# GpSimd's diagonal scale tiles wait for the ratio of the two softmax sums instead of for the reciprocals

## The chip, the cores and the metric

One Trainium2 chip, all eight cores. Each core runs the same program on its own rows: the batch has four sequences of 256 tokens, and two cores share a sequence. Both compute the whole attention of their sequence, and each finishes 128 of its tokens. Nothing is exchanged between cores. The metric is the device time of the slowest core in microseconds (us).

## The reference

One decoder layer in three steps, each on a layer-normed input with a residual: differential attention, a token-routed product with context matrices, and a mixture of experts with a shared expert. The change lies in the attention, which for each of 16 heads (4 groups of 4 heads share keys and values) is

```
a1 = softmax(q1 k1^T * scale + causal mask)      # 256 x 256
a2 = softmax(q2 k2^T * scale + causal mask)
diff = a1 - lam * a2
out  = diff @ v                                  # then a group norm and @ Wo
```

The output after the third step is x of shape (4, 256, 256).

## The kernel before, in words

**The attention's tiles.** The 256 tokens are two blocks of 128 queries, called t = 0 and t = 1. Block 0 sees 128 keys, block 1 sees 256. Heads go in groups g = 0 to 3 of four. A unit u = 2g + l is one of the two softmaxes of a group. For each unit and block TensorE writes the scores (`scores`, L1156, with the mask added by L1153), VectorE takes the negated row maxima (`maxima`, L767, tile nmax), and ScalarE takes the exponentials into `probs` with their row sums into `sums` (`exps`, L524).

**Folding the two softmaxes.** With s1 and s2 the row sums of the two softmaxes, the kernel forms e1 + ratio * e2 from the unnormed exponentials, where ratio = (1/s2) * (-lam) * s1, and scales the rows by 1/s1 later. So `ratios(g, t)` on VectorE issues two small instructions: the reciprocals of the eight sums (L773, tile inv, semaphore a_inv) and then the ratio of the four heads (L775, `scalar_tensor_tensor` with two inputs in SBUF, 128x4, semaphore a_ratio).

**The difference** for t = 1 is done on VectorE in `difference(g, 1)`: a wait for a_ratio, a one-element copy (`apart`, L676, tile passed), and four `scalar_tensor_tensor` of 128x256 (L784, tile probs), one a head. For t = 0 and g = 0 to 2 it is done on GpSimd in `difference(g)`: a multiplication by the ratio (L398) and an addition (L401), both 128x512. For t = 0 and g = 3 VectorE does it, in four instructions of 128x128 (also L784).

**The scale tiles.** Row scaling by 1/s1 is folded into the transpose of the probabilities: TensorE multiplies them by a diagonal matrix whose diagonal holds 1/s1 (`transpose`, L1178). GpSimd builds these matrices as identity times inv, in `scale(g, t)` (L390, tile scale_t): one instruction of 128x512 for four heads, and for the last group and block four of 128x128, one a head.

**The order on each engine is written out by hand.** GpSimd: scale(0,0), difference(0), then for each g: scale(g,1), own_tokens(g-1) (L407 twice, L410 once), the routing masks once at g = 2 (L421, L424), scale(g+1,0), difference(g+1) while g+1 is at most 2. VectorE: for each g: ratios(g,1), difference(g,1), the maxima of unit 2g+3, a copy of a transposed block out of PSUM (L793), ratios(g+1,0), then for g+1 = 2 group statistics (L806, L816), and the maxima of unit 2g+4, block 0 and block 1. TensorE waits for the difference of block 1 before it transposes the two blocks of keys that belong to it (16 matmul records in a group), and VectorE's next copies wait for those transposes. What follows the attention (group norm, output projection, routed product, experts) starts from the last group's transposes.

Of the kernel before, what the change touches and what calls it, by code (L numbers as in the profile page):

```python
# [67 lines left out]
def build(nc, a, out):  # L68
    ctx = ExitStack()
    with ctx:  # L70
# [3 lines left out]
        def sem(name):  # L74
            return ctx.enter_context(nc.semaphore(name))
# [59 lines left out]
        with ExitStack() as attention:  # L135
# [47 lines left out]
        a_s, a_max, a_exp, a_inv, a_ratio, a_diff, a_scale = (  # L183
            [sem("a_%s%d" % (n, t)) for t in range(NT)] for n in ("s", "max", "exp", "inv", "ratio", "diff", "scale"))
# [152 lines left out]
        def _(pool):  # L337
# [42 lines left out]

            def scale(g, t):

                pool.wait_ge(a_inv[t], g + 1)
                if g > 0:
                    pool.wait_ge(a_tr, 3 * g if t == 1 else 3 * g - 2)

                whole = slice(0, REP),
                for hs in (slice(h, h + 1) for h in range(REP)) if g == NG - 1 and t == 1 else whole:
                    n = hs.stop - hs.start
                    pool.tensor_tensor(scale_t[:, t, hs, :], ident.unsqueeze(1).to_broadcast([P, n, P]),  # L390
                                       inv[:, g % 2, t, 0, hs].unsqueeze(2).to_broadcast([P, n, P]), ALU.mult
                                       ).then_inc(a_scale[t], 1)
# [10 lines left out]
            def own_tokens(g):  # L403
# [6 lines left out]
                pool.tensor_tensor(own[:, g, :], own_part[:, g, 0, :], own_part[:, g, 1, :], ALU.add).then_inc(g_own, 1)  # L410

            scale(0, 0)
            difference(0)
            for g in range(NG):
                scale(g, 1)
                if g > 0:
                    own_tokens(g - 1)
                if g == NG - 2:

                    pool.wait_ge(t_reached, E1 + 1)  # L420
                    pool.tensor_tensor(routed[:, 1:E1 - 1, :], reached[:, 0:E1 - 2, :], reached[:, 1:, :], ALU.subtract  # L421
                                       ).then_inc(t_routed, 1)
                    pool.wait_ge(t_routed, 1)
                    pool.tensor_tensor(half_routed[:, :, :].rearrange("p e t -> p (e t)"), routed[:, :, :].rearrange("p e t -> p (e t)"),  # L424
                                       const[:, C_PLUS_HALF:C_PLUS_HALF + 1].to_broadcast([P, E1 * P]), ALU.mult
                                       ).then_inc(t_routed, 1)
                if g + 1 < NG:
                    scale(g + 1, 0)
                if g + 2 < NG:
                    difference(g + 1)  # L430
# [1091 lines left out]
```

## Time and profile before

| | us |
|---|---|
| median of 3 runs (lowest, highest) | 110.83 (110.16, 110.83) |
| the profiled execution, its own time | 109.43 |
| its span, slowest core (core 2) | 107.6 |
| spans of the eight cores | 105.8 to 107.6 |
| busy in the span of core 2: TensorE matmul, VectorE, ScalarE, GpSimd | 85.3, 90.8, 61.7, 55.3 |

The span runs from the first to the last instruction of a core. The profiled execution's own time holds its span and 1.8 us around it. Busy time counts an instruction from its issue to its end, so an instruction that is held up after its issue counts as busy for the whole of it. PE is TensorE, DVE is VectorE, ACT is ScalarE, POOL is GpSimd.

### The profile page before, as it was taken

The page shows a single profiled execution, that of the slowest core. Times are in us where ns is not written, and L with a number is a line of the kernel's source. Part 1 is how long each engine was busy: PE and PEld are TensorE (multiplying, and loading weights), DVE is VectorE, ACT ScalarE, POOL GpSimd, SP SyncE. Part 2 cuts the span into 40 slices and gives each one's busy share as a digit, 9 for nine tenths or more (in the row PEclk, how much of TensorE's full clock was granted, in tenths as well). Part 3 has the DMA queues.
Part 4 walks back from the last instruction along what each step waited for, and adds up shares of the span by engine and source line. Part 5 has one row for each costly group of instructions (what it writes and reads, how often), then busy time and mean ns, then how long its engine had stood idle before and what let it go on. Part 6 is the DMA issues. An engine that isn't in the chain of part 4 may idle for free.

```text
span 107.6 us, 1797 instructions; the slowest of 8 cores (105.8 to 107.6 us)
## 1 busy us (share of the span) xinstructions
PE 85.3 (79%) x583; PEld 66.9 (62%) x590; DVE 90.8 (84%) x202; ACT 61.7 (57%) x199; POOL 55.3 (51%) x70
## 2 busy tenths in 40 slices
PE   4977899998896468943986987797599992899990
PEld 1455579484794258633953865386376791889970
DVE  3679989899999999999869999897895699997501
ACT  4011698999996786985850838394962432233400
POOL 5294034039302990699234977169944999800000
PEclk9999999999999999999589999999999999679999
DMA  3789999999960000000000000000000000000001
GB/s 85 173 227 283 311 308 319 332 351 287 316 189 0 0 0 6 0 0 0 0 6 3 0 0 3 0 6 0 0 0 0 3 0 0 0 0 0 6 0 49
DMA packets 5778, 8.78 MB, mean 82 GB/s; under 512 B 420, under 2 KB 4741, under 8 KB 5768
## 3 DMA queue, kind: packets, MB, share of 16 engines
q1 hardware_dynamic: 5768, 8.66, 26.8%
q8 instruction: 5, 0.08, 0.3%
q14 instruction: 5, 0.04, 0.1%
HBM read 8.52 MB, written 0.13 MB: 80 GB/s over the span
## 4 chain that ended last, share of the span: by engine, by line
DVE 50%; PE 31%; DMA 6%; issue 4%; POOL 3%; SPq 2%; ACT 1%; DVEq 0%
DVE nmax L767 7%; DVE probs L784 7%; PE bank L1178 7%; DVE ratio L775 7%; DMA small<-dram_small 6%; DVE hid L992 3%; PE bank L1362 3%; PE bank L1320 2%; PE bank L1363 2%; DVE row_sum L851 2%; PE bank L1156 2%; DVE diff_t L793 2%; DVE qt L760 2%; DVE rt L1076 2%; PE bank L1137 2%
## 5 line engine op out<-in xcount | busy, mean ns | idle before, releaser
L524 ACT ACTIVATE probs<-bank,nmax 128x128 f32<-128x128 f32 (+1 forms) x64 | 26.0, 438 | 3.8 <-DVE nmax L767 3.8
L390 POOL TENSOR_TENSOR scale_t<-const,inv 128x512 f32<-128x512 f32 (+1 forms) x11 | 9.1, 839 | 20.0 <-DVE inv L773 19.9
L1178 PE MATMUL bank<-scale_t,probs 128*128 128x128 f32 x96 | 14.3, 305 | 4.3 <-DVE probs L784 4.0
L1178 PEld LDWEIGHTS bank<-scale_t,probs 128*128 128x128 f32 x96 | 12.9, 212 | 5.6 <-DVE probs L784 5.1
L767 DVE TENSOR_REDUCE nmax<-bank 128x4 f32<-128x512 f32 (+1 forms) x16 | 14.6, 944 | 0.2 <-PE bank L1156 0.2
L524 ACT ACTIVATION_READ_ACCUMULATOR probs<-bank,nmax 128x1 f32 x64 | 14.4, 225 | 0.0
L1156 PE MATMUL bank<-kt,qt 128*128 128x128 f32 (+1 forms) x64 | 12.5, 315 | 0.0
L1096 PE MATMUL bank<-filler 128*128 128x512 bf16 x35 | 10.6, 437 | 1.7 <-DVE filler L679 1.4
L784 DVE SCALAR_TENSOR_TENSOR probs<-probs,ratio 128x256 f32<-128x256 f32 (+1 forms) x20 | 10.3, 572 | 0.0
L1156 PEld LDWEIGHTS bank<-kt,qt 128*128 128x128 f32 x64 | 9.8, 193 | 0.2
L1153 PE MATMUL bank<-mask,ident_b 128*128 128x256 bf16 (+1 forms) x20 | 6.0, 300 | 3.9 <-ACT probs L524 3.7
L270 POOL TENSOR_TENSOR gu_lo<-gu,gu_hi 128x704 fp32r<-128x704 f32 x5 | 8.5, 1714 | 0.0
L633 ACT ACTIVATE gate_t<-bank,half_b 128x176 f32<-128x176 f32 (+1 forms) x9 | 3.8, 424 | 7.6 <-PE bank L1368 7.1
L775 DVE SCALAR_TENSOR_TENSOR ratio<-inv,lam,sums 128x4 f32<-128x4 f32 x8 | 7.7, 960 | 0.3
L1114 PE MATMUL bank<-wqkv,xt 128*128 128x128 f32 (+1 forms) x32 | 6.5, 349 | 1.4 <-DMA wqkv<-dram_wqkv 1.4
L1096 PEld LDWEIGHTS bank<-filler 128*128 128x128 bf16 x38 | 3.7, 109 | 5.7 <-issue 2.2
L1153 PEld LDWEIGHTS bank<-mask,ident_b 128*128 128x128 bf16 x24 | 2.3, 96 | 7.1 <-issue 6.2
L270 POOL TENSOR_TENSOR dn_lo<-dn,dn_hi 128x1024 fp32r<-128x1024 f32 (+1 forms) x3 | 6.5, 2187 | 0.0
L1362 PE MATMUL bank<-gu_hi,xnt 128*128 128x352 f32 x16 | 6.3, 393 | 0.0
L1114 PEld LDWEIGHTS bank<-wqkv,xt 128*128 128x128 f32 x32 | 4.6, 206 | 2.5 <-DMA wqkv<-dram_wqkv 2.0
L547 ACT ACTIVATE gu_hi<-gu 128x704 fp32r<-128x704 f32 x8 | 5.9, 782 | 0.0
L1363 PE MATMUL bank<-gu_lo,xnt 128*128 128x352 f32 x16 | 5.8, 362 | 0.0
(182 smaller groups left out, 216.3 us busy)
## 6 DMA issues: line engine op xcount, KB each, us to landing
gu<-dram_gu SPq DMA_DIRECT2D x4, 704.0 KB, 13.5
dn<-dram_dn SPq DMA_DIRECT2D x1, 1664.0 KB, 19.8
ct<-dram_ctx SPq DMA_DIRECT2D x1, 1024.0 KB, 9.5
sgu<-dram_sgu SPq DMA_DIRECT2D x1, 712.0 KB, 8.9
wqkv<-dram_wqkv SPq DMA_DIRECT2D x1, 512.0 KB, 6.5
wo<-dram_wo SPq DMA_DIRECT2D x1, 512.0 KB, 6.6
x_in<-dram_x SPq DMA_DIRECT2D x1, 256.0 KB, 2.6
wqkv<-dram_wqkv SPq DMA_DIRECT2D x2, 128.0 KB, 5.3
```

What stands on the lines that cost most here:

```text
L270: return engine.tensor_tensor(lo, w, hi.bitcast(F32), ALU.subtract)
L390: pool.tensor_tensor(scale_t[:, t, hs, :], ident.unsqueeze(1).to_broadcast([P, n, P]), inv[:, g % 2, t, 0, hs].unsqueeze(2).to_broadcast([ ...
L524: ins = act.activation(prob(u, t)[:, h, :], score(u, t)[:, h, :], ACT.Exp, bias=nmax[:, u % 2, t, h:h + 1], accum_out=sums[:, g % 2, t, l, ...
L767: dve.tensor_reduce(nmax[:, u % 2, t, :], score(u, t), AX_X, ALU.max, negate=True).then_inc(a_max[t], 1)
L775: dve.scalar_tensor_tensor(ratio[:, gb, t, :], inv[:, gb, t, 1, :], lam[:, 5:6], sums[:, gb, t, 0, :], ALU.mult, ALU.mult).then_inc(a_rati ...
L784: ins = dve.scalar_tensor_tensor(p, prob(2 * g + 1, t)[:, h, :], ratio[:, g % 2, t, h:h + 1], p, ALU.mult, ALU.add)
L1096: pe.matmul(bank[:, b, :], filler[:, 0:P], filler[:, :], start=True, stop=True)
L1114: last = pe.matmul(o, xt[:, c, t * P:(t + 1) * P], wqkv[:, c, cols], start=c == 0, stop=c == ND - 1)
L1153: pe.matmul(o[:, hs, n - P:], ident_b[:, :], mask[:, hs, :], start=True, stop=False, skip_group_check=True)
L1156: last = pe.matmul(o[:, h, :], qt[:, REP * g + h, t * P:(t + 1) * P], kt[:, half, g, 0:n], start=False, stop=True, skip_group_check=True)
L1178: last = pe.matmul(bank[:, head_bank(g, k, h), h * P:(h + 1) * P], prob(2 * g, t)[:, h, s * P:(s + 1) * P], scale_t[:, t, h, :], start=Tru ...
L1362: pe.matmul(o, lhs, rhs[0], start=start, stop=False, skip_group_check=True)
```

## The change

One wait of GpSimd in `scale(g, t)`: it waits for a_ratio[t], which VectorE's ratio instruction (L775) raises, where it waited for a_inv[t], which the reciprocal (L773) raises. The ratio instruction itself waits for a_inv[t], so the new wait includes the old one. The wait stands ahead of all eight calls of `scale`, so of all 11 instructions on L390.

```diff
             def scale(g, t):
 
-                pool.wait_ge(a_inv[t], g + 1)
+                pool.wait_ge(a_ratio[t], g + 1)
                 if g > 0:
                     pool.wait_ge(a_tr, 3 * g if t == 1 else 3 * g - 2)
```

## Rows read from the trace of the kernel before

**Rows 1.** Spans and mean granted TensorE clock of two of the cores.
```profile
core 2: 107.6 us, clock 0.968
core 5: 105.8 us, clock 1.000
```

**Rows 2.** The chain that ended last, core 2: shares of the span by line.
```profile
DVE nmax L767 7%; DVE probs L784 7%; PE bank L1178 7%; DVE ratio L775 7%; DMA small<-dram_small 6%; DVE hid L992 3%; PE bank L1362 3%; PE bank L1320 2%; PE bank L1363 2%; DVE row_sum L851 2%; PE bank L1156 2%; DVE diff_t L793 2%; DVE qt L760 2%; DVE rt L1076 2%; PE bank L1137 2%
```

**Rows 3.** Groups: busy, mean ns of one, idle before and releaser.
```profile
L390 POOL TENSOR_TENSOR scale_t<-const,inv 128x512 f32<-128x512 f32 (+1 forms) x11 | 9.1, 839 | 20.0 <-DVE inv L773 19.9
L775 DVE SCALAR_TENSOR_TENSOR ratio<-inv,lam,sums 128x4 f32<-128x4 f32 x8 | 7.7, 960 | 0.3
```

**Rows 4.** Timeline, g = 0, t = 0: start, duration, engine, line, tiles.
```profile
23.06 1.10 DVE L775 SCALAR_TENSOR_TENSOR ratio<-inv,lam,sums 128x4 f32<-128x4 f32 x1
...
23.11 1.04 POOL L390 TENSOR_TENSOR scale_t<-const,inv 128x512 f32<-128x512 f32 x1 [4.89 <-DVE inv L773]
24.24 1.04 POOL L398 TENSOR_TENSOR probs<-probs,ratio 128x512 f32<-128x512 f32 x1
```

**Rows 5.** Timeline of VectorE, g = 0, t = 1.
```profile
26.64 1.10 DVE L775 SCALAR_TENSOR_TENSOR ratio<-inv,lam,sums 128x4 f32<-128x4 f32 x1
27.77 0.15 DVE L676 CAST passed<-filler 128x1 f32<-128x1 bf16 x1
27.85 1.66 DVE L784 SCALAR_TENSOR_TENSOR probs<-probs,ratio 128x256 f32<-128x256 f32 x4
...
27.85 0.47 DVE L784 SCALAR_TENSOR_TENSOR probs<-probs,ratio 128x256 f32<-128x256 f32 x1
```

**Rows 6.** Timeline of VectorE and GpSimd, g = 1, both blocks.
```profile
34.30 1.10 DVE L775 SCALAR_TENSOR_TENSOR ratio<-inv,lam,sums 128x4 f32<-128x4 f32 x1
35.32 1.81 DVE L767 TENSOR_REDUCE nmax<-bank 128x4 f32<-128x512 f32 x2
...
36.60 1.26 POOL L401 TENSOR_TENSOR probs<-probs 128x512 f32<-128x512 f32 x1
...
37.27 0.61 DVE L775 SCALAR_TENSOR_TENSOR ratio<-inv,lam,sums 128x4 f32<-128x4 f32 x1
37.98 2.82 DVE L784 SCALAR_TENSOR_TENSOR probs<-probs,ratio 128x256 f32<-128x256 f32 x4
...
37.98 1.15 DVE L784 SCALAR_TENSOR_TENSOR probs<-probs,ratio 128x256 f32<-128x256 f32 x1
...
38.81 0.58 POOL L407 TENSOR_TENSOR own_part<-ao,const 128x128 f32<-128x128 f32 x1
```

**Rows 7.** Timeline of VectorE and GpSimd, g = 2, both blocks.
```profile
43.79 1.10 DVE L775 SCALAR_TENSOR_TENSOR ratio<-inv,lam,sums 128x4 f32<-128x4 f32 x1
...
47.29 1.10 DVE L775 SCALAR_TENSOR_TENSOR ratio<-inv,lam,sums 128x4 f32<-128x4 f32 x1
48.50 2.51 DVE L784 SCALAR_TENSOR_TENSOR probs<-probs,ratio 128x256 f32<-128x256 f32 x4
...
48.34 0.40 POOL L407 TENSOR_TENSOR own_part<-ao,const 128x128 f32<-128x128 f32 x1
```

**Rows 8.** Timeline of VectorE, g = 3, both blocks.
```profile
55.54 1.10 DVE L775 SCALAR_TENSOR_TENSOR ratio<-inv,lam,sums 128x4 f32<-128x4 f32 x1
56.75 1.13 DVE L784 SCALAR_TENSOR_TENSOR probs<-probs,ratio 128x128 f32<-128x128 f32 x4
58.02 0.46 DVE L775 SCALAR_TENSOR_TENSOR ratio<-inv,lam,sums 128x4 f32<-128x4 f32 x1
...
60.10 0.61 DVE L784 SCALAR_TENSOR_TENSOR probs<-probs,ratio 128x256 f32<-128x256 f32 x1
```

**Rows 9.** Timeline of TensorE, core 2; the last row is of core 5.
```profile
34.01 0.74 PE L1156 MATMUL bank<-kt,qt 128*128 128x128 f32 x4
...
51.07 3.60 PE L1178 MATMUL bank<-scale_t,probs 128*128 128x128 f32 x16 [1.65 <-DVE probs L784]
...
50.80 2.05 PE L1178 MATMUL bank<-scale_t,probs 128*128 128x128 f32 x16 [1.65 <-DVE probs L784]
```

## The prediction

> **What bounds the kernel now.** I read the cores first, then the chain of waits, the groups, and the timeline of VectorE and GpSimd from 20 to 62 us. Core 2 is slowest; the cores lie 1.8 us apart, and the fastest is the one whose granted clock never fell [rows 1]. The chain runs on VectorE for most of the attention, and 7% of the span stands on the ratio, L775 [rows 2]. That is odd: the instruction handles 128x4 elements, yet its mean is 960 ns, 7.7 us in eight of them [rows 3]. The timeline says why. The ratio is issued at 23.06, GpSimd's scale at 23.11; they end at 24.16 and 24.15 [rows 4]. The same holds at 26.64, 34.30, 43.79, 47.29 and 55.54 [rows 5 to 8]. The two exceptions fit too. At 37.27 the ratio ends at 37.88, 0.02 behind L401, which ends at 37.86 [rows 6]; at 58.02 it takes 0.46 beside a scale of one head [rows 8]. I read this as mutual exclusion: a VectorE instruction with two SBUF inputs and a GpSimd instruction do not run together, and the second waits out the first. The maxima, which read PSUM, are not held: the pair at 35.32 spans L398 and L401 and takes 1.81 for 1536 elements [rows 6]. Nor is the one-element copy.
>
> **Whose turn it is.** An L784 of 128x256 takes 0.47 alone [rows 5]. At 37.98 it is held by the scale, which ran 1.04 from 37.82, and ends at 39.13, 0.27 after it [rows 6]. So 0.20 of its 0.47 is a lead-in that a hold hides, and the exclusive part is 0.27. L407 takes 0.40 alone [rows 7] and 0.58 when held; it ends at 39.39, 0.26 after the L784 that it followed [rows 6], so GpSimd's lead-in is 0.14. VectorE therefore gets its turn if it is issued over 0.06 ahead of GpSimd; at 23.06 against 23.11 it was not. When both queue, they alternate, 0.53 a pair.
>
> One rule speaks against this reading. The Trainium skill, SBUF — State Buffer, section "Who interferes with whom", has the pair of ports that VectorE and GpSimd share go to whoever issues first. The start times here disagree: the ratio was issued 0.04 earlier and was held. By that rule the ratio would hold up the scale, not the reverse, and this change would free nothing; that is the second rival below.
>
> **The change, part by part.** Let r be the issue of a block-0 ratio.
>
> (a) *The ratio gets short.* No row shows one alone. By lead-in plus the 0.02 seen behind L401 [rows 6] it is 0.22. The floor is the copy's 0.15, the ceiling the 0.47 of a 128x256 [rows 5]. I take 0.22: 4 elements are nearest to the floor. VectorE's next instruction comes 0.88 earlier.
>
> (b) *GpSimd starts later.* A wait for the ratio is answered 0.08 after its end (24.16 to 24.24) [rows 4]. The scale moves from r+0.05 to r+0.30, and all that is queued behind it on GpSimd with it. L401 came 2.30 after r (34.30 to 36.60) [rows 6], now 2.55, and ends at r+3.81. SP's queue and ScalarE are not touched.
>
> (c) *What is late next*, once a group; the finish is the last L784 of each difference, since TensorE's transposes start from it (51.07, idle 1.65 until then) [rows 9], and the next copies and ratios on VectorE from those.
>
> - g = 0. L401 ends at 23.06 + 3.81 = 26.87. The block-1 ratio came at r+3.58 [rows 4, 5] and comes 0.88 sooner at most, at r+2.70, behind L401's issue at r+2.55, so it is held, ends at 26.90 the scale runs 26.98 to 28.02. The first L784, issued 0.11 behind the ratio's end (27.74 to 27.85) [rows 5], is 0.03 behind the scale's issue and is held. The four take 1.66 less 0.20 more: 29.48, against 29.51. Gain 0.03.
> - g = 1. The maxima now wait: their scores end at 34.75 [rows 9], so they start 0.57 earlier, not 0.88. The block-1 ratio followed their start by 1.95 [rows 6], so it is issued at 36.70 = r+2.40, ahead of L401 at r+2.55 by 0.15, over the 0.06 needed. It passes ahead of L401. The first L784 is then held by L401 to r+3.81 and ends at 4.08; the scale, queued, takes 1.04 - 0.14 more: 4.98; then 5.25 and two pairs of 0.53: r+6.31. Before: 37.98 + 2.82 = 40.80 = r+6.50. Gain 0.19.
> - g = 2. The block-1 ratio came at r+3.50, now at r+2.62 at the earliest: behind L401 (2.55). It ends at 3.83, the scale runs 3.91 to 4.95, the first L784 ends at 5.22, three pairs of 0.53: 6.81. Before: 48.50 + 2.51 = 51.01 = r+7.22; there the block-1 scale had overtaken the ratio [rows 7]. Gain 0.41.
> - g = 3, block 0. The difference is on VectorE and held by the scale until r+1.34; then 1.13 - 0.20: 2.27. Before: 57.88 = r+2.34 [rows 8]. Gain 0.07.
> - g = 3, block 1, counted from 58.02: scales of one head, 0.40 alone, the first 0.30 to 0.70; then L784 at 0.97, 1.50, 2.03, 2.56. Before 60.71, which is 2.69 [rows 8]. Gain 0.13.
>
> Sum: 0.03 + 0.19 + 0.41 + 0.07 + 0.13 = 0.83, some 0.8 us. Behind it everything follows in a fixed chain. Of the 7.7 us, 8 x 0.22 = 1.8 stay, so 5.9 vanish from the ratio; most come back as a longer first L784 or a ratio held by L401, because GpSimd's queue is late next. With (a) at its floor each stretch gains 0.07 more, some 1.2 in all; at its ceiling it loses 0.25 in each, and the sum is 0.4 slower.
>
> The profiled execution was 109.43 on a span of 107.6; it would be 108.6 on 106.8. It lies 1.4 below the median of the runs shown, so I carry the difference to the median: 110.0 us.
>
> **Rivals.**
>
> *More comes back* (0.2): GpSimd is the smaller brake than I make it, because VectorE wins more turns, as where a block-1 ratio of g = 0 or 2 also passes ahead of L401. Then g = 2 finishes like g = 1, 6.81 - 6.31 = 0.50 sooner, g = 0 some 0.5 too, and with it 1.8 in all: 109.0. For it: the margins are hundredths. Against it: at g = 2 the group statistics stand ahead of the maxima.
>
> *Nothing comes back* (0.15): the ratio is held anyway, or the block-1 ratio of g = 1 loses its turn to L401 (a margin of 0.15 less the 0.06). Then g = 1 runs as g = 2 does and ends at r+6.81 instead of 6.31; that 0.5 leaves 0.3: 110.5. If the rule above decides and the change frees nothing, it is 110.8.
>
> *Slower* (0.15): TensorE's clock. At g = 2 it idles 1.65 ahead of the transposes. On core 2 the 16 records then took 3.60, at the lower level of 1.2 GHz, on core 5 the same took 2.05 [rows 9]. With the scores of the next unit sooner and the transposes bound to GpSimd, this idle stretch gets some 0.25 longer at g = 1 and g = 2. If that costs the slowest core one more such fall in each of the two, with 1.55 each, it ends 3.1 - 0.8 = 2.3 slower, 113.1; with one, 0.75 slower, 111.6. It decides from the point where TensorE's clock is granted low at 40.9 too. For it: core 2's mean clock of 0.968 shows that such falls come in this kernel [rows 1]. Against it: the waits that end sooner also bring TensorE's work closer together.
>
> **How the numbers follow.** The forecast case, 0.2 to 1.2 faster, has 0.5. By over 1% means below 109.7 (1% is about what a measurement of this kernel can tell from no change). The forecast puts most of its chance at 109.7 to 110.6 and 0.08 below; the first rival adds 0.2. Slower by over 1%, above 111.9: two falls of the clock, 0.09. Faster 0.28, same 0.63, slower 0.09. The range, 108.9 to 111.3, holds the forecast with both ends of (a), the first rival and the second; it leaves out most of the third.
>
> **What would show it.** Right: L775 at 0.2 to 0.25 in block 0; L390 released by the ratio; a first L784 of over 1 us in blocks where the scale stands ahead; at g = 2 a block-1 ratio that ends 0.02 behind L401; the last L784 of g = 2 some 0.6 earlier in the span. Wrong: a ratio still near 1.1, a first L784 of 0.47 in each group, L401 ahead of the ratio at g = 1, or a slowest core whose clock falls at another place than here.

## The result, and the profile after

The kernel got slower: 110.83 us median against 110.16 for the kernel before (42 runs each), ratio 1.0062 with a 95% interval of 1.0042 to 1.0081. Forecast were 0.8 us less; measured are 0.7 us more. The profiled execution took 110.65 on a span of 108.9. The medians are over all executions, while every ratio leaves out those in which one die ran longer at a lower granted clock and those more than 1.5% above the fastest of their kernel, and the profile of e14 is of such a left-out one.

The step that the change is about came as forecast. These are the groups of the changed kernel's slowest core (core 4), columns as in [rows 3]:

```profile
L784 DVE SCALAR_TENSOR_TENSOR probs<-probs,ratio 128x256 f32<-128x256 f32 (+1 forms) x20 | 12.6, 689 | 0.0
L775 DVE SCALAR_TENSOR_TENSOR ratio<-inv,lam,sums 128x4 f32<-128x4 f32 x8 | 3.9, 485 | 0.3
L390 POOL TENSOR_TENSOR scale_t<-const,inv 128x512 f32<-128x512 f32 (+1 forms) x11 | 9.3, 857 | 20.2 <-DVE ratio L775 19.9
```

The ratio went from 7.7 to 3.9 us, and the scale is now released by it. But L784 grew: 12.6 us, where the page of before had 10.3. Of the 3.8 us that left the ratio, 2.3 came back there. What was left was lost in three places.

**Place 1: the block-1 ratio of g = 1 lost its turn.** The timeline of core 4, g = 1, VectorE and then GpSimd; r is the issue of the block-0 ratio, here 34.22:

```profile
34.22 0.22 DVE L775 SCALAR_TENSOR_TENSOR ratio<-inv,lam,sums 128x4 f32<-128x4 f32 x1
34.71 1.82 DVE L767 TENSOR_REDUCE nmax<-bank 128x4 f32<-128x512 f32 x2 [0.27 <-PE bank L1156]
...
36.68 1.25 DVE L775 SCALAR_TENSOR_TENSOR ratio<-inv,lam,sums 128x4 f32<-128x4 f32 x1
...
38.04 1.29 DVE L784 SCALAR_TENSOR_TENSOR probs<-probs,ratio 128x256 f32<-128x256 f32 x1
...
34.52 1.04 POOL L390 TENSOR_TENSOR scale_t<-const,inv 128x512 f32<-128x512 f32 x1 [6.57 <-DVE ratio L775]
35.52 1.04 POOL L398 TENSOR_TENSOR probs<-probs,ratio 128x512 f32<-128x512 f32 x1
36.64 1.27 POOL L401 TENSOR_TENSOR probs<-probs 128x512 f32<-128x512 f32 x1
38.01 1.04 POOL L390 TENSOR_TENSOR scale_t<-const,inv 128x512 f32<-128x512 f32 x1
```

The block-0 ratio is 0.22, on the point. The maxima wait for their scores, as forecast. The block-1 ratio is issued at 36.68 = r+2.46, where I had 2.40; L401 at 36.64 = r+2.42, where I had 2.55. So L401 goes first, and the ratio waits for all of it: it ends at 37.93, the scale starts at 38.01, and the last L784 ends 6.78 behind r, where it was 6.51 before and 6.31 was forecast.

**Place 2: TensorE's clock.** The 16 transposes of that difference, in the slowest core and in core 1:

```profile
41.06 3.66 PE L1178 MATMUL bank<-scale_t,probs 128*128 128x128 f32 x16 [1.93 <-DVE probs L784]
```

```profile
41.49 2.05 PE L1178 MATMUL bank<-scale_t,probs 128*128 128x128 f32 x16 [1.93 <-DVE probs L784]
```

The first takes 3.66, the second 2.05. Both cores idled 1.93 ahead of it. The same stretch in the kernel before (core 2) had 1.47:

```profile
40.86 2.05 PE L1178 MATMUL bank<-scale_t,probs 128*128 128x128 f32 x16 [1.47 <-DVE probs L784]
```

The windows of core 4 in the changed kernel, then in the kernel before, give the granted clock (the number behind the last parentheses, those of POOL):

```profile
41.06:44.50 3.44, 3.44 (x16) 3.44 (x17) 1.94 (x4) 2.84 (x13) 0.00 (x0) 0.51 0.00 0
44.50:48.00 3.50, 3.39 (x42) 2.45 (x42) 3.01 (x7) 1.96 (x10) 2.04 (x2) 1.00 0.00 0
```

```profile
41.25:43.30 2.05, 2.05 (x18) 2.04 (x19) 1.95 (x4) 1.47 (x9) 0.00 (x0) 1.00 0.03 8
```

0.51 is the lower level, 1.2 GHz. Six of the eight cores of the changed kernel fell there in the profiled execution, none in the kernel before. In a core that falls, VectorE's next block-0 ratio comes 3.9 to 4.6 us behind the last L784 instead of 2.98.

At g = 2 it went the other way. There TensorE waits for the exponentials ahead of the block-0 transposes, 1.43 us in the kernel before (core 2) and 0.99 in the changed one (core 1):

```profile
47.70 0.38 PE L1153 MATMUL bank<-mask,ident_b 128*128 128x512 bf16 x1 [1.43 <-ACT probs L524]
```

```profile
47.88 0.38 PE L1153 MATMUL bank<-mask,ident_b 128*128 128x512 bf16 x1 [0.99 <-ACT probs L524]
```

Core 2 of the kernel before fell at g = 2 [rows 9]; no core of the changed kernel did.

**Place 3: handed on behind the attention.** VectorE of core 4 in the changed kernel, and the GpSimd instruction beside it:

```profile
62.17 0.16 DVE L824 COPY gtmp<-bank 128x3 f32<-128x3 f32 x1
62.25 1.03 DVE L826 TENSOR_TENSOR gtmp<-gtmp 128x3 f32<-128x3 f32 x1
...
61.57 1.70 POOL L270 TENSOR_TENSOR sgu_lo<-sgu,sgu_hi 128x712 fp32r<-128x712 f32 x1
```

And in the kernel before (core 2):

```profile
62.51 0.67 DVE L826 TENSOR_TENSOR gtmp<-gtmp 128x3 f32<-128x3 f32 x1
...
61.47 1.70 POOL L270 TENSOR_TENSOR sgu_lo<-sgu,sgu_hi 128x712 fp32r<-128x712 f32 x1
```

L826 squares three group means, both inputs in SBUF. GpSimd's first weight piece, L270, ends at 63.27 and 63.17, and L826 ends 0.01 behind it both times. GpSimd came out of the attention later relative to VectorE than before, so L826 is held 0.36 longer. TensorE waits for it, 0.63 us in the changed kernel and 0.28 in the kernel before (core 4 of each):

```profile
63.34 0.38 PE L1213 MATMUL bank<-gtmp,const 128*128 128x3 f32 x2 [0.63 <-DVE gtmp L826]
```

```profile
62.17 0.39 PE L1213 MATMUL bank<-gtmp,const 128*128 128x3 f32 x2 [0.28 <-DVE gtmp L826]
```

Right behind it stands a second fall of the clock. In core 4 of the changed kernel it starts at 64.9 and lasts 6.8 us:

```profile
64.90:68.30 3.40, 3.23 (x8) 2.43 (x9) 3.24 (x8) 2.62 (x5) 2.32 (x3) 0.50 0.01 2
68.30:71.70 3.40, 3.40 (x10) 1.62 (x9) 1.89 (x5) 1.69 (x4) 0.00 (x0) 0.50 0.00 0
```

In the kernel before four cores fell near 65 us, each for half as long. From the last L784 to the end of the span it is 48.4 us in core 4 here, 47.0 in the one core of this kernel that didn't fall near 65 (core 7), and 46.9 in core 2 before. Core 4 ends its last L784 at 60.45, core 2 before at 60.71 [rows 8]: the 1.2 us between the two profiled executions (109.43 and 110.65) lie, for their slowest cores, wholly behind the attention, where the changed kernel has its second fall. Inside the attention each of the two has one fall.

**The balance in cores without a fall**, each stretch from its ratio to its last L784, before and after:

| | forecast | before | after | difference |
|---|---|---|---|---|
| g = 0 | -0.03 | 6.45 | 6.30 | -0.15 |
| g = 1 | -0.19 | 6.51 | 6.78 | +0.27 |
| g = 2 | -0.41 | 7.23 | 6.77 | -0.46 |
| g = 3, block 0 | -0.07 | 2.34 | 2.28 | -0.06 |
| g = 3, block 1 | -0.13 | 2.70 | 2.60 | -0.10 |
| L826 | 0 | 0.67 | 1.03 | +0.36 |
| sum | -0.83 | | | -0.14 |

So without the clock the change is worth 0.14 us. By this balance what makes it slower than before is the clock, at g = 1, near 65 us, or both; the experiments test g = 1.

### The profile page after: what moved, and what is told of

Same layout as the page of the kernel before. It is cut to its first block, busy times and chain, and to the rows that moved or that the text cites. A ratio compares the mean times of both kernels' runs of the same rounds, so it can differ in the third digit from the quotient of the medians.

```text
span 108.9 us, 1797 instructions; the slowest of 8 cores (106.6 to 108.9 us)
## 1 busy us (share of the span) xinstructions
PE 87.6 (80%) x583; PEld 68.3 (63%) x590; DVE 88.0 (81%) x202; ACT 61.5 (56%) x199; POOL 56.0 (51%) x70
## 4 chain that ended last, share of the span: by engine, by line
PE 45%; DVE 39%; issue 4%; ACT 4%; DMA 3%; POOL 2%; DVEq 0%
DVE probs L784 9%; PE bank L1114 7%; DVE nmax L767 7%; PE bank L1178 5%; PE bank L1156 4%; PE bank L1301 3%; PE bank L1096 3%; DMA x_in<-dram_x 3%; DVE ratio L775 3%; DVE hid L992 3%; PE bank L1362 3%; PE bank L1320 2%; PE bank L1363 2%; PE bank L1137 2%; DVE rt L1076 2%
## 5 line engine op out<-in xcount | busy, mean ns | idle before, releaser
L390 POOL TENSOR_TENSOR scale_t<-const,inv 128x512 f32<-128x512 f32 (+1 forms) x11 | 9.3, 857 | 20.2 <-DVE ratio L775 19.9
L1096 PE MATMUL bank<-filler 128*128 128x512 bf16 x35 | 11.7, 472 | 1.7 <-DVE filler L679 1.4
L784 DVE SCALAR_TENSOR_TENSOR probs<-probs,ratio 128x256 f32<-128x256 f32 (+1 forms) x20 | 12.6, 689 | 0.0
L270 POOL TENSOR_TENSOR gu_lo<-gu,gu_hi 128x704 fp32r<-128x704 f32 x5 | 8.5, 1719 | 0.0
L1114 PE MATMUL bank<-wqkv,xt 128*128 128x128 f32 (+1 forms) x32 | 7.5, 403 | 0.1
L270 POOL TENSOR_TENSOR dn_lo<-dn,dn_hi 128x1024 fp32r<-128x1024 f32 (+1 forms) x3 | 6.5, 2183 | 0.0
L1114 PEld LDWEIGHTS bank<-wqkv,xt 128*128 128x128 f32 x32 | 5.8, 262 | 1.0 <-DMA wqkv<-dram_wqkv 0.5
L1417 PE MATMUL bank<-const,hid 128*128 128x128 f32 (+1 forms) x14 | 2.3, 280 | 4.2 <-DVE hid L1029 4.2
L1362 PE MATMUL bank<-gu_hi,xnt 128*128 128x352 f32 x16 | 5.5, 347 | 0.0
L1193 PE MATMUL bank<-diff_t,v 128*32 128x128 f32 x96 | 4.4, 282 | 1.0 <-DVE qt L760 0.9
```

The lines of the kernel that those rows point to most:

```text
L270: return engine.tensor_tensor(lo, w, hi.bitcast(F32), ALU.subtract)
L784: ins = dve.scalar_tensor_tensor(p, prob(2 * g + 1, t)[:, h, :], ratio[:, g % 2, t, h:h + 1], p, ALU.mult, ALU.add)
L1096: pe.matmul(bank[:, b, :], filler[:, 0:P], filler[:, :], start=True, stop=True)
L1114: last = pe.matmul(o, xt[:, c, t * P:(t + 1) * P], wqkv[:, c, cols], start=c == 0, stop=c == ND - 1)
L1362: pe.matmul(o, lhs, rhs[0], start=start, stop=False, skip_group_check=True)
```

## The experiments

Theory C: the longer idle stretch of TensorE at g = 1 brings the falls, and they bring the loss. Theory H: L826 takes 0.36. Rival D: the loss lies in the dependences, the clock is a companion. Medians compare with the kernel before on the same chip, which had 111.16 for the first four, 110.64 for the next four, 110.15 for e9 to e12, and 111.24 for the last two. A ratio is read where both are given.

**e1, the changed kernel again.** 

> The changed kernel once more, as the yardstick of this set. Theory C (clock): the attention gains 0.5 us in each undisturbed core, but TensorE's idle stretch ahead of the 16 transposes of g = 1 is 1.93 us instead of 1.47, and in most cores the granted clock falls to 1.2 GHz there; those 16 records take 3.6 us instead of 2.05, so 0.3 to 0.8 us slower than before in all. Rival D (dependences): the 0.5 us is lost behind the attention or in the late block-1 difference of g = 1, whatever the clock does; then cores with and without a fall at g = 1 end alike.

111.49 us, ratio 1.0114 (1.0068 to 1.0159); slower again. Five of eight cores fell at g = 1. Over all cores of the executions compared, the mean granted clock was 0.963 against 0.973 for the kernel before, and not one core of the changed kernel kept full clock throughout, where one in eight did before. In the two profiled executions of the changed kernel the eleven cores that fell at g = 1 have spans of 107.5 to 108.9, the five others 106.6 to 107.6, where D had both end alike. Three of the eleven also have the long fall near 65 us; without them the highest is 108.5.

**e2, filler in the idle stretch.**

```diff
                 for k in ORDER:
+                    if k == ORDER[1] and g in (1,):
+                        pe.wait_ge(*evacuated(g - 1, ORDER[2]))
+                        warm(transposed_bank(g, k), 5)
                     transpose(g, k, all_heads)
```

> The changed kernel with five filler matmuls (bf16, 128x512, into a bank that is free there) on TensorE between the block-0 transposes of g = 1 and the wait for the block-1 difference. C: the filler ends near 40.7 us, before the difference does (41.4), so it delays nothing; no fall near 41 us, the 16 records take 2.05 in every core, and the kernel is 0.5 to 1.3 us faster than the changed kernel, 109.3 to 109.8. D: no change against the changed kernel.

TensorE of core 4:

```profile
39.57 1.24 PE L1096 MATMUL bank<-filler 128*128 128x512 bf16 x5
41.66 2.05 PE L1178 MATMUL bank<-scale_t,probs 128*128 128x128 f32 x16 [0.85 <-DVE probs L784]
```

No core fell at g = 1; all had 6.78 and then 2.98. The ratio is 1.0052 (0.9991 to 1.0113), against 1.0114 unfilled, and rests on three executions; the median is 111.15 against 111.49. The time moved the way C says, by 0.3 (medians) to 0.7 us (ratios) where 0.5 to 1.3 were expected, and it is not told apart from either kernel.

**e3, the same filler in the kernel before.** 

> The kernel before with the same five filler matmuls at g = 1: the control. C: the kernel before shows no fall at g = 1, so there is nothing to win, within 0.3 us of before; if the filler itself were a gain, the gain of the run above would not be the change's. D: no change.

111.25 us, ratio 1.0061 (1.0017 to 1.0104): slightly slower, against both expectations. No core fell at g = 1, one fell at g = 2 (50.4 us), four near 9 us, ahead of anything that the filler touches. Filler is no gain in itself.

**e4, the old wait for g = 1 alone.**

```diff
-                pool.wait_ge(a_ratio[t], g + 1)
+                pool.wait_ge(a_inv[t] if g == 1 else a_ratio[t], g + 1)
```

> The change undone for g = 1 alone, both blocks: scale waits for the reciprocals there and for the ratio in g = 0, 2 and 3. C: g = 1 is as before (6.5 us from the block-0 ratio to the last L784, idle 1.47), no fall near 41 us, g = 0, 2 and 3 keep their gain, 0.15 + 0.45 + 0.16 = 0.76: 0.5 to 0.8 us faster than before. D with the loss behind the attention: no faster than the changed kernel by more than the 0.27 of g = 1.

In the trace just as expected: 6.30, 6.51, 6.77, 2.28, 2.60, idle 1.47, no fall at g = 1 in any core. The time is that of before, 1.0003 (0.9946 to 1.0060), 110.65 against 111.16 in medians. The expectation of 0.5 to 0.8 faster had left out the 0.36 of L826; with it 0.4 remain, which the interval holds. The mean span over the cores of the compared executions is 107.0, against 108.1 in e1 and 107.1 in the kernel before. So undoing g = 1 alone takes the loss away, some 1.1 us in the mean core against e1, of which 0.27 is the turn of Place 1.

**e5 and e6, L826 with one input from PSUM**, in the changed kernel and in the kernel before.

```diff
-                dve.tensor_tensor(gtmp[:, 1, gs], gtmp[:, 1, gs], gtmp[:, 1, gs], ALU.mult).then_inc(g_dev, 1)
+                dve.tensor_tensor(gtmp[:, 1, gs], bank[:, DEV_BANK[k], gs], gtmp[:, 1, gs], ALU.mult).then_inc(g_dev, 1)
```

> The changed kernel with the square of the group means (L826) reading one of its two inputs from PSUM instead of both from SBUF. Theory H (handed on): behind the attention GpSimd's first weight piece (L270, 1.70 us) starts 0.3 to 0.4 us later against VectorE than before, and L826, two SBUF inputs, waits out its end: 1.03 us instead of 0.68. Freed, L826 takes 0.15 to 0.2, and the stretch from the last L784 to the end is 0.8 us shorter, 46.2 instead of 47.0 in a core without a fall of the clock. Rival D2 (something else behind the attention is late by 0.35): the stretch stays at 47.0 or shortens by less than 0.3.

> The same edit on the kernel before, the counterpart. H: L826 goes from 0.68 to 0.15 or 0.2 and the stretch behind the last L784 from 46.7 to 46.2: the same end as the changed kernel with this edit, so the 0.35 that the change lost there is this instruction's. D2: the stretch of the two kernels still differs by 0.35.

VectorE of core 0 in e5:

```profile
61.06 0.15 DVE L826 TENSOR_TENSOR gtmp<-bank,gtmp 128x3 f32<-128x3 f32 x1
61.59 0.43 DVE L809 BATCH_NORM_STATS2 gstat<-bank 128x6 f32<-128x256 f32 x1 [0.38 <-PE bank L1193]
```

L826 takes 0.15 in all 16 cores, beside the same L270. From the last L784 to the end it is 46.4 to 46.6 in cores without a fall there, in both kernels, where it was 46.7 before and 47.0 after. H holds: the 0.36 is this instruction's. The gain is 0.6, not 0.8, because L809 then waits 0.38 for TensorE. In e5 four cores still fell at g = 1, as L826 comes later. Medians 110.05 and 110.23; the ratios, 1.0043 (0.9987 to 1.0099, three executions) and 1.0079 (1.0011 to 1.0147), show no gain, and the second is a loss that the shorter stretch does not explain. e6 had falls at g = 2 in four cores (48.7 to 51.7 us), one did in the kernel before.

**e7, the block-1 ratio of g = 1 earlier.**

```diff
             for g in range(NG):
-                ratios(g, 1)
+                if g != 1:
+                    ratios(g, 1)
...
                     maxima(2 * g + 4, 0)
+                    if g == 0:
+                        ratios(1, 1)
                     maxima(2 * g + 4, 1)
```

> The changed kernel with the block-1 reciprocals and ratio of g = 1 issued between the two maxima of unit 4 instead of behind them, so that the ratio does not meet L401. Theory C: the ratio gets its turn between the scale and L398 (0.2 to 0.4 us), the last L784 of g = 1 comes at 6.2 to 6.3 us from the block-0 ratio instead of 6.78, TensorE's idle stretch there is at most 1.5, and no core falls near 41 us; 0.5 to 1.2 us faster than the changed kernel. Rival D: GpSimd's queue sets the end of g = 1 whatever the ratio does, 6.7 or more, and the falls stay.

VectorE, GpSimd and TensorE of core 0:

```profile
35.37 1.03 DVE L775 SCALAR_TENSOR_TENSOR ratio<-inv,lam,sums 128x4 f32<-128x4 f32 x1
36.33 1.21 DVE L767 TENSOR_REDUCE nmax<-bank 128x4 f32<-128x1024 f32 x1
37.46 0.14 DVE L676 CAST passed<-filler 128x1 f32<-128x1 bf16 x1
37.52 2.75 DVE L784 SCALAR_TENSOR_TENSOR probs<-probs,ratio 128x256 f32<-128x256 f32 x4
...
35.34 1.04 POOL L398 TENSOR_TENSOR probs<-probs,ratio 128x512 f32<-128x512 f32 x1
36.46 1.27 POOL L401 TENSOR_TENSOR probs<-probs 128x512 f32<-128x512 f32 x1
37.69 1.22 POOL L390 TENSOR_TENSOR scale_t<-const,inv 128x512 f32<-128x512 f32 x1
...
40.33 2.05 PE L1181 MATMUL bank<-scale_t,probs 128*128 128x128 f32 x16 [1.38 <-DVE probs L784]
```

The ratio lost the turn to L398 (35.34 against 35.37), not as expected, and was held for 1.03. That did no harm: it is done before L401, and the first L784 queues during L401 and goes ahead of the scale, which is held instead (1.22). The last L784 comes at 6.23. Idle 1.38, no fall at g = 1 in any core. 109.68 us; 0.9971 (0.9899 to 1.0043) against before. Against the changed kernel that is some 1% less, by way of two comparisons with the kernel before (0.9971 here, 1.0062 and 1.0114 there). All eight cores fell near 62 to 65 us, three of them for the double 6.8 us; in the kernel before four of eight fell there, none for so long.

**e8, six more copies ahead of the difference in the kernel before.**

```diff
                 dve.wait_ge(a_ratio[t], g + 1)
-                apart()
+                for _ in range(7 if g == 1 else 1):
+                    apart()
```

> The kernel before with six more one-element copies on VectorE (about 0.42 us) ahead of the block-1 difference of g = 1: no wait of GpSimd is touched, only TensorE's idle stretch at g = 1 grows from 1.47 to about 1.9. C: falls of the clock near 41 us appear in most cores, as in the changed kernel, the 16 records take 3.6 there, and the mean span grows by 0.4 plus 0.7 to 1.2. Rival (the falls hang on something else of the change): 0.4 us slower and no falls near 41.

A miss of the set-up: the idle stretch stayed 1.46 and the last L784 at 6.51. The first L784 is held by the scale until 38.86 anyway [rows 6], and the copies passed under that hold. It shows that VectorE's time behind the ratio is free there; of C it says nothing. 110.09 us, 0.9987 (0.9929 to 1.0045). Five of its cores fell at g = 2 (47.9 to 51.1 us), though nothing that TensorE waits for had moved.

**e10 and e13, copies ahead of the last L784 of g = 1, in the kernel before; e14, e13 with the filler of e2.**

```diff
                     p = prob(2 * g, t)[:, h, :]
+                    for _ in range(6 if g == 1 and h == REP - 1 else 0):   # 10 in e13 and e14
+                        apart()
                     ins = dve.scalar_tensor_tensor(p, prob(2 * g + 1, t)[:, h, :], ratio[:, g % 2, t, h:h + 1], p,
```

> The kernel before with six one-element copies on VectorE ahead of the last of the four L784 of g = 1, where no hold hides them. C: the last L784 ends 0.3 to 0.45 us later (6.8 to 6.95 instead of 6.51), TensorE's idle stretch grows from 1.47 to 1.8 or 1.9, and falls near 41 us come in several cores, with 16 records of 3.6 us; the mean span grows by 0.7 to 1.3. Rival (the falls hang on something else in the change): 0.3 to 0.45 us slower and no falls near 41.

> The kernel before with ten instead of six copies ahead of the last L784 of g = 1, so that TensorE's idle stretch there is what the changed kernel has. C: the last L784 ends at 6.95 us, the idle stretch is 1.9, and 3 to 7 of the eight cores fall near 41 us, with 16 records of 3.6 us there; mean span 0.8 to 1.3 longer than before. Rival (the falls hang on something else of the change): 0.45 slower and at most one core falls.

> The same with five filler matmuls in that idle stretch. C: the same 6.95, no core falls near 41 us, and the mean span is 0.4 to 0.9 shorter than without the filler. Rival: as many falls as without it.

e10: six copies gave only 0.17 us (6.68, idle 1.64), as GpSimd's own instruction hid the rest; one of eight cores fell at g = 1. 110.55 us, 1.0035 (0.9978 to 1.0092). e13: 6.92 and idle 1.87; four of eight fell there. TensorE of core 1, which fell, and of core 4, which did not:

```profile
41.31 2.86 PE L1180 MATMUL bank<-scale_t,probs 128*128 128x128 f32 x16 [1.87 <-DVE probs L786]
```

```profile
41.25 2.05 PE L1180 MATMUL bank<-scale_t,probs 128*128 128x128 f32 x16 [1.87 <-DVE probs L786]
```

No wait of GpSimd is touched in e13, so the falls don't hang on the change's wait but on what TensorE does. e14 has the same 6.92, and none of its cores fell at g = 1, while five fell at g = 2 (48.6 to 52.9 us). That is as many as in e8, so it does not show that falls move from g = 1 to g = 2. Medians 111.35 and 111.18 on few runs (4 and 5), 1.0108 (0.9934 to 1.0282) for e13: too few to price it.

All profiled executions, one of each kernel, eight cores each. The idle stretch is that ahead of the 16 transposes of g = 1; the last column counts the cores that fell near 65 us (61 to 68), and behind "long" those that stayed low for 6.8 us:

| kernel | idle, us | fell at g = 1 | fell at g = 2 | L826, us | fell near 65 |
|---|---|---|---|---|---|
| e11 | 1.05 | 0 | 1 | 0.15 | 2 |
| e7 | 1.38 | 0 | 0 | 1.03 | 8, long 3 |
| e9 | 1.38 | 0 | 0 | 0.15 | 1 |
| before | 1.47 | 0 | 1 | 0.67 | 4 |
| e4 | 1.47 | 0 | 0 | 1.03 | 3, long 2 |
| e6 | 1.47 | 0 | 4 | 0.15 | 2 |
| e8 | 1.47 | 0 | 5 | 0.68 | 4 |
| e10 | 1.64 | 1 | 1 | 0.68 | 6 |
| e13 | 1.87 | 4 | 0 | 0.68 | 7 |
| after | 1.93 | 6 | 0 | 1.03 | 7, long 2 |
| e1 | 1.93 | 5 | 0 | 1.03 | 5, long 1 |
| e5 | 1.93 | 4 | 0 | 0.15 | 0 |
| e3, filled | 0.39 | 0 | 1 | 0.68 | 4 |
| e14, filled (1.87 unfilled) | 0.80 | 0 | 5 | 0.68 | 6 |
| e2, filled (1.93 unfilled) | 0.85 | 0 | 0 | 1.03 | 4, long 1 |
| e12, filled | 0.30 | 0 | 0 | 0.15 | 1 |

One core each of e6 and e8 fell near 38 us, ahead of that stretch, and did not idle the 1.47 there. The table says three things. With 1.47 us idle at g = 1 none of 30 cores fell there, with 1.93 15 of 24 did. At g = 2 the falls go with the old wait: 18 of 64 cores in the kernels that have it there, none of 64 in those with the new one (e12 with filler there). And near 65 us they go with the length of L826, in e5 and e6 with nothing else changed: 6 of 40 cores with 0.15, 31 of 48 with 0.68 and none of them long, 27 of 40 with 1.03, nine of them long. Where L826 takes 1.03, the stretch from the last L784 to the end is 47.0 to 47.3 without a fall near 65, 47.3 to 47.9 with a short one and 48.4 to 48.6 with a long one.

**e9 and e11, both repairs, with and without the change; e12, e9 with filler at g = 1 and g = 2.** The edits are those of e7 and e5; e12's filler has `g in (1, 2)`.

> The changed kernel with both repairs: the early block-1 ratio of g = 1 and the square with one PSUM input. Theories C and H together: g = 1 ends at 6.23 us from its block-0 ratio, the stretch behind the last L784 is 46.4 to 46.5, no fall near 41 and fewer near 64; 1.0 to 1.8 us faster than before. Rival D: the gains don't add, less than 0.6 us faster than before.

> The kernel before with the same two repairs, without the change: what is the change worth once both are in? C and H: g = 1 ends at 6.4, g = 0 at 6.45, g = 2 at 7.22, g = 3 as before, the stretch behind it is 46.4; the combined kernel is faster by 0.15 + 0.2 + 0.45 + 0.16, 0.9 us, in an undisturbed core. D: the two are equal.

> The combined kernel with five filler matmuls at g = 1 and at g = 2 between the block-0 transposes and the wait for the block-1 difference. C: they fill 1.1 of the 1.4 and 1.6 us of idle time and delay nothing, so falls of the clock between 38 and 55 us disappear; 0 to 0.4 us faster than the combined kernel. Rival: there are no such falls left to remove, and the filler brings nothing or costs.

e9: 108.57 us, 0.9883 (0.9833 to 0.9934). e11: 109.26 us, 0.9980 (0.9940 to 1.0021). So with the two holds out of the way the change brings 0.7 us, as it was meant to; its parts in e9 are 6.30, 6.23, 6.77 against e11's 6.44, 6.10, 7.22 (g = 1 is 0.13 worse with the change, and 0.3 better without it than I expected; g = 0 and 2 are 0.59 better with it). No core of e9 fell at g = 1 or g = 2, and one fell near 65. e12: 107.98 us on six runs, 0.9844 (0.9788 to 0.9900); TensorE of core 4:

```profile
38.40 1.24 PE L1099 MATMUL bank<-filler 128*128 128x512 bf16 x5
39.94 2.05 PE L1181 MATMUL bank<-scale_t,probs 128*128 128x128 f32 x16 [0.30 <-DVE probs L784]
```

It is the fastest version, 2.2 us below the kernel before in medians. Its step over e9 is not resolved by the intervals.

## Why the prediction was wrong, point by point

- *What bounds the kernel, and that the pair of engines exclude each other*: right. The ratio is 0.22, as (a) said; the scale starts 0.30 behind r; the first L784 took 1.29, 1.29 and 1.30 where the scale stands ahead; lead-in and alternation gave g = 0, 2 and 3 to within 0.12. The largest miss is g = 0, where L401, like that of g = 1, came 0.13 sooner than I had it, and here that was a gain.
- *Step (c), g = 1*: wrong in sign, +0.27 instead of -0.19, and it is a term of (b). I set L401 at the old distance of 2.25 behind the scale. In that distance were 0.09 in which L398 waited for the old, long ratio: 24.15 to 24.24 [rows 4]. With the ratio long done, L398 is issued 0.04 ahead of the scale's end (35.52 against 35.56), so L401 comes 0.13 earlier than forecast. The block-1 ratio came 0.06 later. The margin that I gave as 0.15 less 0.06 was gone. Where a turn is decided by hundredths, each gap in the chain that leads up to it has to be asked whom it waited for, and whether that wait is still there.
- *"Behind it everything follows in a fixed chain"*: wrong, 0.36 us. I checked the shared turn in the attention and not behind it. GpSimd's L270 starts 0.36 later against VectorE's last L784 (0.75 behind its end before, 1.11 now), and the next instruction of VectorE with two inputs in SBUF beside a long one of GpSimd paid for it. That L826 waited for L270 already stood in the trace of before.
- *The clock*, the slower rival with 0.15: at g = 1 this is what happened, in place and mechanism. I had the idle stretch grow by 0.25 there and it grew by 0.46, since the block-0 transposes also came earlier against the difference. I priced a fall at 1.55 on top of a gain of 0.8; the gain was 0.14, and a fall put off the next block-0 ratio by 0.4 to 1.6 (after, e1, e5). At g = 2 the rival was wrong: the idle stretch ahead of the 16 transposes stayed at 1.64, the one ahead of it went from 1.43 to 0.99, and falls went away. This is the point that I had given against the rival, that waits that end sooner bring TensorE's work closer together. Near 65 us I had looked for nothing, and there the falls got longer.
- *The second rival*, the lost turn at g = 1, came true as well (6.78, where it had 6.81), and the forecast case and it were not combined with the clock, though the lost turn is what lengthens the idle stretch.
- *The absolute number*: the measured 110.83 lies between the 108.9 and 111.3 that I named, by luck. The three runs of the kernel before that I had started from have a median of 110.83, 0.67 above that of its 42 runs.
- *The rule of the Trainium skill*, SBUF — State Buffer, section "Who interferes with whom", that issue order decides who is held: this case bears it out where the two lie farther apart (37.52 against 37.69 in e7 went to VectorE, which was first), and not within some 0.05 us of start times. 36.68 against 36.64 went to GpSimd, which was first; 23.06 against 23.11 in the kernel before [rows 4] also went to GpSimd, which was second by its start.

What is not settled: how much of the 0.7 us each part holds. Cores without a fall are 0.14 faster, so by the balance the clock is left as the cause of the loss; that filling the stretch (e2), undoing g = 1 (e4) and the earlier ratio (e7) each remove the falls there and bring the ratio from 1.0114 to 1.0052, 1.0003 and 0.9971 supports it. But the falls at g = 1 stand against those at g = 2 that the change took away. From the first ratio to the last L784, falls included, the mean is 36.4 us over the 24 cores of after, e1 and e5, and 36.7 over the 32 of before, e3, e6 and e8; in the two profiled executions after and before alone it is 36.7 and 36.4. So on this sample a net loss inside the attention is not shown. Behind the last L784 it is: 47.6 in the mean where L826 takes 1.03, 47.0 where it takes 0.68, which is the 0.36 and the longer falls. e5, which takes the hold of L826 away and leaves g = 1 as it is, could have priced this, but its ratio rests on three executions. The trace gives no rule for which core falls.

## What to carry to other kernels

In this kernel the two engines that take turns behave like one queue: an instruction held for 0.9 us is not 0.9 us to be had, since the wait moves to the next instruction that needs the turn, here first to L784 and then to L826. Before moving such an instruction, list every later instruction of VectorE with two SBUF inputs beside GpSimd's work up to the end of the kernel, and take the hold away where it is cheap, as by reading one input from PSUM (L826 from 1.03 to 0.15). And where TensorE waits for the step that moves, its idle stretch is part of the price: a stretch 0.46 us longer cost a core that fell up to 1.6 us. Count the falls over all cores, all stretches and more than one execution: one execution of each kernel showed six cores falling at g = 1 against none, and not that the same change removes falls at g = 2.

## What the runs showed of the hardware

- The clock: with 1.93 us idle ahead of the 16 transposes, 15 of 24 cores were granted 1.2 GHz in them, with 1.47 none of 30; with matmuls on filler in that stretch none of 16 cores fell there, in two kernels (e2, e14).
- Near 65 us a wait of TensorE that is only 0.35 us longer (0.63 against 0.28) came with falls twice as long: 9 of 40 cores low for 6.8 us where L826 takes 1.03, none of 48 where it takes 0.68. A long fall there made the stretch to the end 1.3 us longer than none.
- A VectorE instruction of 128x3 took 0.15 with one input in PSUM, and 1.03 with two inputs in SBUF beside a GpSimd instruction of 1.70: that an instruction is tiny does not make its hold small.
- Turns can go to VectorE in a way that pays: at 37.52 against 37.69 (e7) VectorE queued first during L401, and the scale took 1.22 instead of 1.04.
